# A 17-tap convolution in split fp16: 15 products of two rates in groups of four batches, or 27 products of one rate in groups of eight

### What is the reference?

```python
h = jnp.maximum(_layernorm(x, axis=-1), 0.0)
xc = jnp.transpose(h, (0, 2, 1))
c = jax.nn.relu(_bn(_conv1d(xc, conv1_w, 0), ...))      # 256 -> 256, 1 tap
c = _bn(_conv1d(c, conv2_w, 8), ...)                    # 256 -> 256, 17 taps
x_conv = jnp.transpose(jax.nn.relu(c + xc), (0, 2, 1))
s = h @ w_se.T + b_se                                   # 3 features
A = jnp.exp(-dist(s)) * adj
x_nmp = A @ jax.nn.relu(h @ w_msg.T + b_msg)
gi, gh = concat([x_conv, x_nmp]) @ w_ih.T + b_ih, h @ w_hh.T + b_hh
out = x + gru(gi, gh, h)
```

### Which lines change?

The phases are eight, and a group has eight batches, so there are four groups. All 27 products ("leaves") go at an eighth of the rate, each with 512 columns; 8 of them have 3 taps and 19 have 2. The tap tables are turned and scaled by one matmul for each block with a diagonal matrix (68 blocks); their sums and splits are made by VectorE and ScalarE beside the first group, leaf by leaf, in a ring of three rows. Each row is stored to DRAM once and loaded again for the later groups. Inputs go through rings of four, results through four banks. The cast of the normalised batch goes from VectorE to ScalarE. Three leaves per group are copied by ScalarE; the other sums are VectorE's, four wide ones (`mixed`) among them, with their counterparts on GpSimd. ScalarE writes each finished phase into the output with stride 8. The order of all four groups is unrolled. The core of the diff:

```diff
-G = 4
+G = 8
-Q = N // 4
-QW = (N + 2 * PAD) // 4
-CW = KD * G * QW
+PHASES = 8
+E = N // PHASES
+EW = (N + 2 * PAD) // PHASES
+CW = KD * G * EW
-PTAPS = [5, 5, 4, 5, 5, 4] + 9 * [2]
+NLEAF = 27
+NALL = NLEAF * NGROUP
+FIVE_TAPS = (0, 1, 3, 4)
+LEAF_TAPS = [3 if p // 3 in FIVE_TAPS and p % 3 < 2 else 2 for p in range(NLEAF)]
+COMMON = (0, 9, 18)
+XRING, WRING, KRING = 4, 3, 4
...
+        def act_high(act, leaf):
+            g, p = divmod(leaf, NLEAF)
+            wait(act, prod_ready, 2 * (leaf - XRING + 1))
...
+            nc.scalar.activation(chs[:, leaf % XRING, 0:n], source(leaf), ACT.Copy).then_inc(ch_ready, 1)
+        def pool_rest(pool, leaf):
+            n = leaf_words(leaf % NLEAF)
+            pool.wait_ge(ch_ready, leaf + 1)
+            nc.gpsimd.tensor_tensor(cls[:, leaf % XRING, 0:n], source(leaf), chs[:, leaf % XRING, 0:n], ALU.subtract)\
+                .then_inc(cl_ready, 1)
...
+        def differences(dve, leaf):
...
+            if p % 3:
+                wait(dve, cl_ready, leaf - 2)
...
+                if p % 3 == 1:
+                    difference(third[:, 0, n], s[:, 0, n], s[:, 1, n])
+                else:
+                    difference(third[:, 1, n], s[:, 0, f], s[:, 1, n])
+                return
...
+            if p == 3:
+                difference(mix[:, :, :], y[:, 1::4, :], y[:, 3::4, :])
...
+        def pe_product(pe, leaf):
+            g, p = divmod(leaf, NLEAF)
+            taps = LEAF_TAPS[p]
+            pe.wait_ge(cl_ready, leaf + 1)
+            if g == 0:
+                pe.wait_ge(tap_rest, p + 1)
+            else:
+                pe.wait_ge(tap_in[leaf % WRING], 16 * ((NLEAF * (g - 1) + p) // WRING + 1))
...
+            for ob in range(KD):
+                if 2 * leaf + ob >= KRING:
+                    before, bob = divmod(2 * leaf + ob - KRING, 2)
+                    if before % NLEAF in COMMON:
+                        pe.wait_ge(scalar_took, taken_by_scalar(before, bob))
+                    else:
+                        pe.wait_ge(vector_took, taken_by_vector(before, bob))
+                steps = [(w, x, t, k) for t in range(taps) for k in range(KD) for w, x in ((wh, xh), (wh, xl), (wl, xh))]
...
+        def dve_take(dve, leaf):
...
+                both = one.unsqueeze(1).broadcast_to([P, 2, N])
...
+                    if p % 3 == 0:
+                        v.tensor_tensor(to[:, ob, :, :], both, to[:, ob, :, :], ALU.add).then_inc(vector_took, 1)
+                    else:
+                        v.tensor_tensor(to[:, ob, half, :], one, to[:, ob, half, :], ALU.add).then_inc(vector_took, 1)
...
+        def act_tap_high(act, p):
+            act.wait_ge(gbc_ready, 1 + (p >= 9) + (p >= 18))
+            act.wait_ge(tap_summed, p // 3 + 1)
+            wait(act, prod_ready, 2 * (p - WRING + 1))
+            if p >= WRING:
+                act.wait_ge(tap_out[p % WRING], 16 * (p // WRING))
...
+        def sp_tap_load(sp, leaf):
...
+            sp.wait_ge(prod_ready, 2 * (leaf - WRING + 1))
+            sp.wait_ge(tap_out[p % WRING], 16 * (NLEAF // WRING))
+            sp.dma_start(ring_row(leaf % WRING)[:, 0:n], taps_dram[p, :, 0:n]).then_inc(tap_in[leaf % WRING], 16)
...
+            for q in range(G):
+                act_h_out(act, q)
+                move(shares[q], shares[q + 1])
+                if q + 2 < G:
+                    act_root(act, q + 2)
+                    act_rows(act, q + 2)
+                if q:
+                    act_y_out(act, q - 1)
...
+            for leaf in range(NALL + 1):
+                g, p = divmod(leaf, NLEAF)
...
+                if leaf:
+                    dve_take(dve, leaf - 1)
+                if leaf + 4 < NALL:
+                    differences(dve, leaf + 4)
+                if g == 0:
...
+                        if (p + 3) % 3 == 0 and p + 3 < NLEAF:
+                            dve_tap_sum(dve, p + 3)
+                        dve_tap_rest(dve, p + 2)
...
```

More of the change, by code:

```diff
@@ L51 @@
 EXPO = 0x7F800000
-PTAPS = [5, 5, 4, 5, 5, 4] + 9 * [2]
[L54 to L64, removed]
+NLEAF = 27
[3 more added lines that the diff above has]
+COMMON = (0, 9, 18)
+LEAF_DIFFS = [0, 1, 1, 1, 1, 1, 2, 1, 1, 2, 1, 1, 1, 1, 1, 2, 1, 1, 3, 1, 1, 1, 1, 1, 2, 1, 1]
+DIFF0 = [sum(LEAF_DIFFS[:p]) for p in range(NLEAF + 1)]
+ND = DIFF0[NLEAF]
+XRING, WRING, KRING = 4, 3, 4
+RING_WORDS = [2 * taps * KD * D for taps in (3, 3, 2)]
+WT_ROW = RING_WORDS[0]
+FINISHED = {13: (0, 0), 14: (4, 1), 16: (2, 2), 17: (6, 3), 22: (1, 4), 23: (5, 5), 25: (3, 6), 26: (7, 7)}
 S_ROWS = [0, 3, 6, 64, 67, 70, 73]
@@ L113, in load_adjacency, with carve_all @@
             .then_inc(done, 16)
[L116 to L130, removed]
+def carve_all(room, parts):
+    start, views = 0, {}
+    for name, shape, dtype in parts:
+        views[name], start = carve(room, start, shape, dtype)
+    return views
+words = lambda parts: sum(int(np.prod(shape)) // (2 if dtype == F16 else 1) for _, shape, dtype in parts)
+Y_WORDS = PHASES * CW
 GATE_WEIGHTS = [
@@ L162, in wait @@
     eng.wait_ge(sem, value)
[L165 to L182, removed]
 def rsqrt_step(eng, link, out, root, value, tmp):
@@ L200, in power_scale, with leaf_words, taken_by_vector, taken_by_scalar @@
     link(eng.tensor_scalar(inverse, power, float(2.0 ** -top), None, ALU.mult))
+def leaf_words(p):
+    return CW if LEAF_TAPS[p] == 3 else CW - 1
+def taken_by_vector(leaf, ob):
+    g, p = divmod(leaf, NLEAF)
+    before = sum(c < p for c in COMMON)
+    return 2 * (NLEAF - len(COMMON)) * g + 2 * (p - before) + ob + 1
+def taken_by_scalar(leaf, ob):
+    g, p = divmod(leaf, NLEAF)
+    return 2 * len(COMMON) * g + 2 * COMMON.index(p) + ob + 1
 def convolution_phase(nc, io, scratch, shared):
-    ident, h_scratch = shared["ident"], shared["h_scratch"]
+    ident, h_scratch, taps_dram = shared["ident"], shared["h_scratch"], shared["taps"]
     by_group = scratch.rearrange("(r g) k p n -> r k p g n", g=G)
@@ L236, in convolution_phase @@
+        kp = [ctx.enter_context(nc.psum_tensor(f"kp{i}", [P, G, E], F32)) for i in range(KRING)]
         x_in = [sem(f"x_in{i}") for i in range(2)]
@@ L291, in convolution_phase @@
-        LN_STEPS = 6
[L293 to L305, removed]
+        prod_ready, vector_took, scalar_took, mixed, low_mixed, fin_ready = map(sem, (
+            "prod_ready", "vector_took", "scalar_took", "mixed", "low_mixed", "fin_ready"))
@@ new lines, in pool_pads, with source @@
+        def pool_pads(pool, g):
+            if g == 1:
+                pool.wait_ge(tap_rest, 18)
+            if g >= 2:
+                for ob in range(KD):
+                    pool.wait_ge(stored[ob], 16 * (g - 1))
+            for w in (0, EW - 1):
+                last = nc.gpsimd.memset(ys[g % 2][:, :, :, :, w], 0.0)
+            last.then_inc(pad_ready, 1)
+        def source(leaf):
+            g, p = divmod(leaf, NLEAF)
+            n = leaf_words(p)
+            if p % 3:
+                return third[:, p % 3 - 1, 0:n]
+            if p == 0:
+                return yflat[g % 2][:, 7, 0:n]
+            return (db if p in (9, 18) else mix)[:, 1, 0:n]
@@ new lines, in act_keep @@
+        def act_keep(act, leaf):
+            g, p = divmod(leaf, NLEAF)
+            for ob in range(KD):
+                act.wait_ge(prod_ready, 2 * leaf + ob + 1)
+                if p == 0 and g:
+                    act.wait_ge(vector_took, taken_by_vector(leaf - 7, ob))
+                elif p == 9:
+                    act.wait_ge(vector_took, taken_by_vector(leaf - 7, ob))
+                elif p == 18:
+                    act.wait_ge(fin_ready, 16 * g + 2 + ob + 1)
+                nc.scalar.activation(fin[:, ob, 0, :], bank(leaf, ob), ACT.Copy).then_inc(scalar_took, 1)
@@ new lines, in weights, with tap_views @@
+        def weights(leaf):
+            n = LEAF_TAPS[leaf % NLEAF]
+            half = n * KD * D
+            row = ring_row(leaf % WRING)
+            return [row[:, i * half:(i + 1) * half].rearrange("p (t k d) -> p t k d", t=n, k=KD) for i in range(2)]
+        def tap_views(p):
+            s, k = divmod(p, 3)
+            table, off, by = {0: (gbc, 0, 1), 1: (pair, 0, 2), 2: (pair, 1, 2), 3: (gbc, 0, 1), 4: (even, 0, 2),
+                              5: (even, 1, 2), 6: (gbc, 0, 1), 7: (odd, 0, 2), 8: (odd, 1, 2)}[s]
+            n = table.shape[1]
+            firsts, seconds = table[:, off:n:2 * by, :], table[:, off + by:n:2 * by, :]
+            return firsts, seconds
@@ new lines, in convolution_phase @@
+        early = ring_row(WRING - 1).bitcast(F32)
+        raw1, at = carve(early, 0, (KD, D))
+        ones, at = carve(early, at, (P,))
+        diag, at = carve(early, at, (P,))
+        sdiag = [None, None]
+        sdiag[0], at = carve(early, at, (P,))
+        sdiag[1], at = carve(early, at, (P,))
+        sq_junk = sb("sq_junk", [P, D])
+        vec = sb("vec", [P, 8, KD])
+        names = "work1 norm2 norm w1max w1pow w1scale w1inv w2max w2pow w2scale w2inv bound cbound"
```

(201 more changed lines are left out.)

1121 lines of the change are left out of this document (458 added, 663 removed).

### What does the profiler show before the change?

How to read it: one execution, slowest core, us unless ns; L and a number is a source line. 1 busy time by engine, 2 the same in 40 slices (tenths; PEclk the granted TensorE clock), 3 DMA queues, 4 the chain that set the end, 5 groups by cost and what they waited for, 6 DMA issues and landing times.

```text
span 2136.6 us, 31803 instructions
## 1 busy us (share of the span) xinstructions
PE 2040.3 (95%) x10722; PEld 1109.5 (52%) x10722; DVE 1523.2 (71%) x2229; ACT 915.0 (43%) x1368; POOL 495.3 (23%) x341
## 2 busy tenths in 40 slices
PE   1889999999999999999799999999999999999997
PEld 1754646464646555554454554545545455454553
DVE  7656565656656566566678888888888888888885
ACT  2533323323233332320455555555555555555553
POOL 2122221313031312131012212222222222222221
PEclk9899999999999999999899999999999999999999
DMA  4001212111111111210643544535345353453531
GB/s 144 33 20 43 76 40 74 44 39 69 49 59 59 57 61 49 79 42 21 138 98 70 109 89 88 113 69 113 81 95 108 70 116 77 100 104 72 118 74 25
DMA packets 249493, 159.57 MB, mean 75 GB/s; under 512 B 140949, under 2 KB 223786, under 8 KB 249194
## 3 DMA queue, kind: packets, MB, share of 16 engines
q1 hardware_dynamic: 231658, 125.17, 25.8%
q10 hardware_dynamic: 17152, 33.56, 4.2%
q0 software_dynamic: 640, 0.28, 0.1%
HBM read 108.63 MB, written 50.33 MB: 74 GB/s over the span
## 4 chain that ended last, share of the span: by engine, by line
PE 50%; DVE 0%; ACT 0%; POOL 0%; issue 0%; POOLq 0%; DVEq 0%; ACTq 0%
PE pg L1664 35%; PE px L1707 8%; PE pu L1684 4%; PE pu L1674 2%; PE pu L1697 1%; POOL al L1337 0%; DVE ex L1572 0%; DVE mg L1560 0%; ACT ah L1425 0%; POOLq L1173 0%; ACT L1420 0%; DVE mg L1557 0%; ACT ex L1420 0%; ACT lin_right L1407 0%; ACT sf L1404 0%
## 5 line engine op out<-in xcount | busy, mean ns | idle before, releaser
L1104 PE MATMUL kp<-ch,w_room 128*128 128x512 f16 (+1 forms) x1472 | 500.1, 340 | 12.9 <-POOL cl L765 7.6
L1104 PE MATMUL kp<-cl,w_room 128*128 128x512 f16 (+1 forms) x1472 | 499.8, 340 | 0.0
L1104 PE MATMUL kp<-ch,w2l 128*128 128x512 f16 (+1 forms) x1472 | 499.4, 339 | 0.0
L1337 POOL TENSOR_TENSOR al<-ex,ah 128x512 f16<-128x512 f32 x128 | 163.8, 1280 | 648.6 <-ACT ah L1425 648.6
L1104 PEld LDWEIGHTS kp<-ch,w_room 128*128 128x128 f16 x1472 | 143.9, 98 | 127.8 <-POOL cl L765 7.7
L1104 PEld LDWEIGHTS kp<-ch,w2l 128*128 128x128 f16 x1472 | 143.9, 98 | 115.9 <-issue 1.7
L1104 PEld LDWEIGHTS kp<-cl,w_room 128*128 128x128 f16 x1472 | 143.9, 98 | 112.9 <-issue 1.1
L1572 DVE SCALAR_TENSOR_TENSOR ex<-ex,mask_t 128x512 f32<-128x512 f32 x128 | 138.1, 1079 | 49.3 <-ACT ex L1420 45.1
L765 POOL TENSOR_TENSOR cl<-y,ch 128x520 f16<-128x520 f32 (+1 forms) x56 | 88.5, 1598 | 361.8 <-ACT ch L798 361.8
L765 POOL TENSOR_TENSOR cl<-mix,ch 128x1056 f16<-128x1056 f32 (+2 forms) x48 | 90.9, 1894 | 284.1 <-ACT ch L798 284.1
L1425 ACT ACTIVATE ah<-ex 128x512 f16<-128x512 f32 x128 | 80.6, 630 | 174.5 <-DVE ex L1572 172.3
(11 more groups left out here) (286 smaller groups left out, 3924.1 us busy)
## 6 DMA issues: line engine op xcount, KB each, us to landing
xa<-in_x SPq DMA_DIRECT2D x32, 512.0 KB, 3.3
h_scratch<-h ACTq DMA_DIRECT2D x32, 512.0 KB, 2.8
conv_scratch<-co_room ACTq DMA_DIRECT2D x16, 1024.0 KB, 4.7
h_next<-h_scratch SPq DMA_DIRECT2D x32, 512.0 KB, 4.6
adj<-in_adj SPq DMA_DIRECT2D x64, 256.0 KB, 6.5
out_t<-in_x SPq DMA_DIRECT2D x128, 128.0 KB, 3.0
xc_t<-conv_scratch SPq DMA_DIRECT2D x32, 512.0 KB, 8.5
adj_t<-in_adj SPq DMA_DIRECT2D x64, 256.0 KB, 6.7
```

Source lines behind the costliest of these rows:

```text
L1104: last = nc.tensor.matmul(bank, w[:, TAP0[p] + t, k, ob * P:(ob + 1) * P], c[:, k, :, t:t + width], start=(i == 0), stop=(i == len(steps) ...
L1337: nc.gpsimd.tensor_tensor(al[m % 2][:, :], ex[m % 2][:, :], ah[m % 2][:, :], ALU.subtract)\
```

### How fast was the old version?

| | us |
|---|---|
| median of 3 runs (lowest, highest) | 2139.74 (2139.59, 2140.11) |
| profiled execution, its span | 2138.37, 2136.6 |
| TensorE busy | 2040.3 (95%) |
| VectorE busy | 1523.2 (71%) |
| ScalarE busy | 915.0 (43%) |
| GpSimd busy | 495.3 (23%) |
| TensorE waits for GpSimd's rest, 130 to 1000 us | 7.6, once |
| TensorE waits for a sum of VectorE, 130 to 1000 us | 5.3, 7 times |

### What did the forecast say?

TensorE was taken to set the convolution stage's time: 125 us fewer products and 15 us of work moved to set-up, against 20 for set-up, 30 for the first group and 10 for waits, give -80 us: 2060 us, range 2020 to 2100.

### What happened to the run time?

The kernel now needs 2.7% less time.

The kernel after takes 2080.57 us (median of 4, 2079.82 to 2082.33), the kernel before beside it 2139.66 us: a ratio of 0.9725 (95% interval 0.9708 to 0.9742), 59 us less. The profiled execution's span is 2079.5 us, 57.1 less than before.

A forecast was written before the change was run, and what follows sets the result against it.

The forecast's parts named there:

- TensorE sets the time, and the new scheme has fewer columns: Convolution stage: TensorE is idle for little; its products fall from 770 to 645 us, 125 us less.
- The first group, +30 us: First group of eight batches: with VectorE's leaf work and eight LayerNorms about 220 us, TensorE alone 190; 30 us lost.
- Set-up for eight batches instead of four, +20 us: Before the first product: eight LayerNorms instead of four, fewer tap transposes returning half of 40 us; first product 20 us later.
- Scattered waits at the bank and ring hand-overs, +10 to 15 us: Scattered waits where banks and rings are handed over give back 10 to 15 us; the sum uses 10.
- The sum: Whole kernel: -125 - 15 + 20 + 30 + 10 = -80 us, so 2060 us.
- The rival, all of VectorE at the slow 2.1 ns: Differences and sums all at 2.1 ns: VectorE 205 us per group, 290 in the first, end about 2170; slower: 0.06.

### Why was the prediction right in direction and range, and where its sum was off?

The forecast was 2060 us (2020 to 2100), the time 2080.57, from 2139.66.

**TensorE sets the time, and the new scheme has fewer columns: right, and the main cause.** The forecast took 125 us of product matmuls off the stage. Eight batches took 228.0 us before and take 190.4 in the second and third group after, with TensorE busy in 226.5 us of it before and in all of it after. With 486 matmuls of 512 columns put back in the groups after the first, the kernel took 2175.02 us, 94.5 more and 1.8% above the kernel before, and the second and third group each grew by 35.0 us for 162 matmuls: the full 0.216 us each. The time is bought with columns.

**The first group, +30 us: the step that failed.** The forecast compared rates over the whole group: VectorE's work in the first group, with the tap sums and rests in it, about 220 us, against 190 us of TensorE. The size of the work was right (VectorE is busy 219.7 us there), but the group takes 279.1 us, 88.7 more than the second. TensorE is idle for 66.1 of these, 57.0 while conv1 of a batch of the next group waits for VectorE's split, and its work takes 22.6 us longer at a lower granted clock (0.78 in leaves 14 to 22). The eight batches of the next group are packed into these leaves, one a leaf, and conv1 of a batch stands one leaf after its turn. Between them lie, in the in-order lists of ScalarE and VectorE, the load, the statistics and the root of a batch two later: a round of 16 to 19 us, once 31, around a product of 5. ScalarE is busy for 72.9 of 155.0 us there, VectorE for 105.2: neither is full. In the later groups the same work is spread over leaves 3 to 22, with two leaves between turn and conv1, and TensorE never waits; no run spread it so in the first group.

How much of this is order was tried by moving work without changing its amount. With each batch turned a leaf earlier the kernel took 2059.98 us; with a batch copied out and split before the later batch's statistics, 2058.78 us and a first group of 258.9 us; with the copy of the last conv1 moved forward too, 2052.01 us and 249.3 us. So order is shown for 30 of the 88.7 us. With most of the tap rests left out on top of that, the kernel took 2042.57 us, VectorE's busy time in the group fell by 22 us and the group by 6.7: rate has a share, about a third of what is taken off. The order cuts both ways: with the split moved still further ahead, to the front of VectorE's list, the kernel took 2061.83 us, since VectorE then stood 38.8 us idle for ScalarE's cast. The Trainium skill, "TensorE: Matmul & The Clock Gate", in the table at its head (engine queue depth), says that the queues of ScalarE and VectorE are strict FIFO. The trace agrees: ScalarE stands 9.3 us before a root whose input VectorE has not made, while a finished turn lies ready in PSUM behind it.

What stays open: with the best order that leaves nothing out, the first group is still 59 us longer than the second. Part of that may be rate after all, as the forecast had it. In leaves 14 to 22 VectorE's 105 us stand against about 76 that TensorE would need alone, an estimate from 312 matmuls at 0.2165 us and 64 short ones at 0.13; and some of the 105 is time in which a VectorE instruction stood beside one of GpSimd, as the last section shows. No run took these apart.

**Set-up for eight batches instead of four, +20 us: wrong.** The first product comes at 140.7 us, 1.3 later. The forecast took 40 us for four more batches and gave half of it back for less tap work. In the traces the copies of the batches out of PSUM start at 41.4 to 99.5 us for four batches before, and at 23.4 to 124.0 for eight after: the second four take 54 us, more than 40. But the first batch is copied 18 us sooner, and the tap matmuls, which before ran on to 131.9 us, end at 122.1. So the saving was put too low, not the batches too high.

**Scattered waits at the bank and ring hand-overs, +10 to 15 us: fewer.** In the second and third group no wait of TensorE appears; for a bank it waits 4.9 us in the first group and 2.3 in the last. Taps streamed from DRAM land in 3.5 to 4.4 us (medians), well inside the two leaves that a ring of three leaves them.

**The sum.** From the forecast -80 us: first group 59 worse, set-up 19 better, hand-overs behind the first group 8 better, the groups at TensorE's pace and the stage after them together 9 better: -57, the difference of the two spans. That the time lies in the range is in part luck: with the first group's error alone it would have been near 2119 us, and errors the other way gave 36 back.

**The rival, all of VectorE at the slow 2.1 ns, 205 us of it in each group, and 2170 us in all: no.** In the second and third group VectorE is busy 150.5 of 190.4 us (forecast 155).

### What carries over to other kernels?

Where one engine is busy without a gap, look for what can be taken off it; repeating some of its instructions in place prices them, here at the full 0.216 us each. A stage's share of busy time doesn't bound a stretch in which in-order engines feed each other: follow one item through the lists of all engines, and ask what stands ahead of it in each, above all work for a later item that waits for a load. Moving such work forward on one engine alone can make it worse, when that engine then waits at the head of its list: here by 10 us.

### What did the runs show of the hardware?

Waiting costs TensorE more than the wait. In the first group its work took 213.0 us against 190.4 for the same matmuls in the second, where the granted clock is 1.00; after a wait the products start 0.43 us apart, the lower of the two clock levels (1.2 GHz), and later 0.22 again. Four rows of the kernel after, behind a wait of 4.2 us:

```profile
254.86 0.63 PE L472 MATMUL kp<-chs,wring 128*128 128x512 f16 x1
...
255.29 0.63 PE L472 MATMUL kp<-cls,wring 128*128 128x512 f16 x1
...
257.56 0.39 PE L472 MATMUL kp<-cls,wring 128*128 128x512 f16 x1
257.78 0.61 PE L472 MATMUL kp<-chs,wring 128*128 128x512 f16 x2
```

The same VectorE instruction varies by a factor of 2.6: the split of 1,024 elements took 1.23 us at 297.87 us of the kernel after, with GpSimd idle, and 3.19 us with the split and the copy moved forward, where it began at 352.17 us, one microsecond into a GpSimd rest of 3.16 us, and ended 1.1 us after it. A rest cut down to 32 elements took 0.18 us by itself, but 1.33 us when it began 0.9 us into a GpSimd rest of 2.19, and ended 0.04 us after it. So VectorE's busy time holds waits for GpSimd. The Trainium skill, "SBUF — State Buffer", section "SBUF: two separate sides", describes a port pair that VectorE and GpSimd share and that one instruction holds to its end; these durations agree with that.

A bank sum that reads one bank twice, as 1,024 elements with a broadcast operand, took 1.22 us, less than two sums of 512 at 0.684.
